# Query loads by head group, another bank for an early product, and rearranged norm splits and last batches in a four-layer kernel on one core

## The chip, the core and the metric

The kernel runs on one core of a Trainium2 chip. The metric is the device time of one launch in microseconds (us). The time before is the median of three runs, 422.68 us (421.71 to 422.83).

The core has five engines that work from queues of their own: TensorE (PE, the matrix products, with PEld for loading their fixed operand), VectorE (DVE), ScalarE (ACT), GpSimd (POOL) and SyncE (SP), which here only issues DMA transfers. The engines wait for each other through counted semaphores.

## The reference, cut to what matters

There are 8 batches of 128 tokens x 512 channels, `x`, and a context `ctx` of the same shape. Four layers are added to `x` in turn:

```python
# L0 attention: per batch and group of 64 channels, att is one number
t, p, g = Wt @ ln(x), Wp @ ctx, Wg @ ctx           # rows of x, p, g are channels here
att = sum(p_group * g_group)
y = Wz_group @ (att * t)_group
x = x + ln(x) + ((y - mean(y)) / sqrt(var(y) + eps)) * gn_w + gn_b     # group norm
# L0 dense: blocks of weights with a scale each
x = x + ln(x) @ (weight_q * fp8_scales).T + bias
# L1 attention: 16 query heads, 4 key and value heads, width 96
h = concat(ctx, ln(x))                             # 256 rows
q, k, v = ln(x) @ Wq.T, h @ Wk.T, h @ Wv.T
x = x + softmax(q k / sqrt(96)) v @ Wo.T
# L1 dense: 8-bit fake quantisation of rows and columns, 16-bit of the bias
q8(a) = round(clip(a / s, -127, 127)) * s,  s = max|a| / 127, or 1 where that is 0
x = x + q8(q8(ln(x)) @ q8(kernel) + q16(bias))
```

## The kernel before

**Numbers.** Products of float32 are made in three passes: each operand is split into a high part and the rest (names ending in `_hi` and `_lo`), and `products` (L89) multiplies high by high (L96), high by low (L97) and low by high (L98). ACT mostly makes the high part and DVE or POOL subtracts it. The last dense layer multiplies small integers in bf16, in one pass.

**Order.** There is no scheduler. For each engine a block of straight code stands in the program; it first defines small functions and then calls them in a hand-written order. `unit` n of `project` is one block of 128 x 512 of keys, values or queries: first those of the context (`CTX_END`), then those of the normalised x (`KV_END`, `Q_END`), by two quads of batches. Results go through the slots `stage` and `stage_v` to DRAM (`spill`, to `q_scratch`, `k_scratch`, `v_scratch`), and come back batch by batch in the attention (`load_q`, `load_k`, `load_v`).

**First part.** Between the units PE does the products of the first layer for four batches (`p_product`, `g_product`, `z`), and two tiny products, `group_sums` and `deviation_sums`, which sum the group norm's statistics over channels. Around these two DVE computes `group_moments` and `group_variance`; POOL takes the root (`group_root`, L463); DVE multiplies it with `att_w` to `gn_s` and makes the shift `gn_t` (`group_affine`, L934). `first_sum` (L946) then adds the scaled product of two batches to the rows `xs`. `x1_statistics` measures these sums, POOL takes the next root (`ln_root`), ACT makes normalised rows (`normalise`), PE turns them (`turn`), ACT and DVE split the result (`turned_high`, `turned_low`), and `ffn` is the product of the L0 dense layer. `second_sum` adds it. The same follows for rows `"l"`, the normalised x of the second attention. Weights of the queries come in six parts (`query_weights`); ACT and POOL split them (`high`, `low`). `small_all` is a strip of tiny statistics tiles.

**Attention.** A loop runs over j = 4 b + g, batch b and group g of four heads. In step j PE makes the scores of j + 2 (`head_scores`), turns the probabilities of j (`prob_transpose`, L1486), multiplies one group of batch b - 1 with the output weights (`merge`, L1513 to 1515), and multiplies the turned probabilities of j - 1 with the values (`attend`, L96 to 98). ACT makes exponentials (L690), POOL scales them (`scale_probs`, L506), ACT and DVE split the result of `attend` to `o_t` (L706, L1078). Three small DMAs per group, `move` (L351), rearrange `o_t` for `merge`. Batches b - 2 and b - 3 go through the last dense layer meanwhile: statistics and quantisation on DVE, `dense_transpose` (L1546) and `dense` (L1558) on PE, the output's quantisation on POOL and ACT. `quant_scale` (L1034) computes a scale from the largest absolute value in four small steps.

**SP's queue in the attention.** All loads and moves are issued by SP, in one order. For batch b the key load stands behind the moves of step j = 4 b - 7, and behind it the query load, whose one DMA covers the 1.5 MB of all 16 heads; the moves of the next group come after it. PE waits for the one semaphore `qt_in` before the scores of group 0.

**PSUM banks.** The scores have four banks, the turned probabilities two (`PT_BANK`), the products with values one (`PV_BANK`), the merge one (`WO_BANK`). Since all `attend` use one bank, `attend(j)` waits for `o_lo` of j - 1, DVE's subtraction.

**Last batches.** After the loop PE does `last_merge(7, 0..3)` in two halves of columns, with `dense_transpose(6)` and `dense(6)` in between, then `dense_transpose(7)` and `dense(7)`. DVE adds the residual (`last_residual`), normalises, and quantises the rows (`quantise_in`: scale, round, subtract the rounding constant, in three passes); ACT copies the turned rows (`quantised`, L709). The output of batch 6 is completed on DVE (`late_scale`, `late_clip`, `late_out`) ahead of the product of batch 7, which ends the kernel in `last_out`. `keep_running` (L1337) is a run of products of no use, there only at the start.

## Time and profile before

| | |
|---|---|
| median of 3 runs | 422.68 us (421.71 to 422.83) |
| profiled execution, whole time | 423.92 us |
| its span in the trace | 422.1 us |
| busy: PE | 394.2 us (93%) |
| busy: PEld | 324.9 us (77%) |
| busy: DVE | 270.5 us (64%) |
| busy: ACT | 206.9 us (49%) |
| busy: POOL | 173.1 us (41%) |
| mean granted clock of PE | 0.973 |
| moved by DMA | 78.40 MB, mean 186 GB/s |

An engine counts as busy while an instruction of it runs; waiting is not busy. A wait is shown as idle time with the engine, tile and line that ended it. The granted clock is a share of full speed: 1.00 is PE's higher level of 2.4 GHz, 0.50 the lower of 1.2 GHz. The span is the traced part of the profiled execution; the 1.8 us between the span and the whole time lie outside the trace. The profiled execution took 1.24 us longer than the median of the plain runs.

### The profile page before, as it was taken

How to read it: one execution, taken by the hardware profiler on the slowest of the kernel's cores; microseconds unless marked ns; L12 is line 12 of the kernel's file. 1: busy time of each engine (PE TensorE's matmuls, PEld its weight loads, DVE VectorE, ACT ScalarE, POOL GpSimd, SP SyncE). 2: the span in 40 equal slices, each digit the busy share in tenths (PEclk: the TensorE clock that was granted, in tenths of full speed). 3: DMA queues.
4: the chain of work that ended last, by engine and by line, in shares of the span. 5: the costliest groups of instructions: out<-in, count | busy, mean ns of one | idle time of the engine just before them, and what ended most of it. 6: DMA issues, size and time to landing. Idle time of an engine off the chain costs nothing.

```text
span 422.1 us, 6234 instructions
## 1 busy us (share of the span) xinstructions
PE 394.2 (93%) x2091; PEld 324.9 (77%) x2098; DVE 270.5 (64%) x542; ACT 206.9 (49%) x512; POOL 173.1 (41%) x155
## 2 busy tenths in 40 slices
PE   8998999997999999999989799999999999999931
PEld 6667787686888878888878688888788887888820
DVE  2678956547454377424476357688687778868875
ACT  4663555643314324353677345655566466655211
POOL 0497662936300000183353123354546455554310
PEclk9998999999999999999999699999999999999985
DMA  7999634142544999899849446482937559320201
GB/s 272 392 394 416 221 110 166 60 119 105 175 149 136 299 400 294 235 340 319 256 175 225 110 110 143 142 194 91 225 91 204 145 170 215 93 62 18 79 26 50
DMA packets 43263, 78.40 MB, mean 186 GB/s; under 512 B 4320, under 2 KB 28896, under 8 KB 41568
## 3 DMA queue, kind: packets, MB, share of 16 engines
q1 hardware_dynamic: 42656, 76.83, 59.6%
q10 hardware_dynamic: 576, 1.18, 0.8%
q8 instruction: 17, 0.28, 0.3%
q14 instruction: 14, 0.11, 0.1%
HBM read 45.48 MB, written 29.36 MB: 177 GB/s over the span
## 4 chain that ended last, share of the span: by engine, by line
PE 76%; DVE 11%; DMA 5%; ACT 3%; issue 2%; SPq 1%; POOL 1%; DVEq 0%; ACTq 0%; POOLq 0%
PE psum L96 14%; PE psum L98 14%; PE psum L97 14%; PE psum L1486 6%; PE psum L1513 4%; PE psum L1515 4%; PE psum L1514 4%; DMA q_t<-q_scratch 3%; PE psum L1399 2%; DMA hid_raw<-in_ctx_quads 2%; PE psum L1401 2%; PE psum L1400 2%; PE psum L1364 2%; PE psum L1558 1%; PE psum L1387 1%
## 5 line engine op out<-in xcount | busy, mean ns | idle before, releaser
L506 POOL TENSOR_TENSOR probs<-probs,small_all 128x1024 f32<-128x1024 f32 x32 | 60.7, 1896 | 87.0 <-DVE small_all L1066 87.0
L690 ACT ACTIVATE probs<-psum,small_all 128x256 f32<-128x256 f32 x128 | 59.3, 485 | 3.3 <-DVE small_all L1059 3.3
L699 ACT CAST p_t<-psum 128x512 fp32r<-128x512 f32 x64 | 34.5, 591 | 41.9 <-PE psum L1486 41.9
L1078 DVE TENSOR_TENSOR o_t<-psum,o_t 96x512 fp32r<-96x512 f32 x32 | 22.0, 686 | 43.0 <-ACT o_t L706 42.8
L989 DVE SCALAR_TENSOR_TENSOR stage<-psum,stage 128x512 fp32r<-128x512 f32 x24 | 16.6, 692 | 42.5 <-ACT stage L659 42.5
L1059 DVE TENSOR_REDUCE small_all<-psum 128x4 f32<-128x1024 f32 x32 | 38.8, 1213 | 6.2 <-PE psum L98 5.6
L1071 DVE TENSOR_TENSOR p_t<-psum,p_t 128x512 fp32r<-128x512 f32 x64 | 40.9, 679 | 0.5 <-ACT p_t L699 0.4
L96 PE MATMUL psum<-k_t,q_t 96*128 96x256 f32 x128 | 38.2, 298 | 2.6 <-DMA q_t<-q_scratch 2.6
L96 PE MATMUL psum<-hid_hi,q_hi 128*128 128x512 f32 x96 | 38.0, 396 | 1.8 <-DVE stage_v L982 1.8
L659 ACT ACTIVATE stage<-psum 128x512 fp32r<-128x512 f32 x24 | 14.4, 599 | 50.5 <-PE psum L98 47.6
L98 PE MATMUL psum<-hid_hi,q_lo 128*128 128x512 f32 x96 | 37.5, 390 | 0.0
L97 PE MATMUL psum<-hid_lo,q_hi 128*128 128x512 f32 x96 | 37.4, 390 | 0.0
L97 PE MATMUL psum<-k_t,q_t 96*128 96x256 f32 x128 | 36.7, 287 | 0.0
L98 PE MATMUL psum<-k_t,q_t 96*128 96x256 f32 x128 | 36.6, 286 | 0.0
L1513 PE MATMUL psum<-o_w_hi,o_t 128*128 128x512 f32 x84 | 36.0, 429 | 0.0
L706 ACT CAST o_t<-psum 96x512 fp32r<-96x512 f32 x32 | 18.6, 582 | 31.8 <-PE psum L98 31.7
L1486 PE MATMUL psum<-consts_sb,probs 128*128 128x128 f32 x256 | 34.1, 277 | 0.0
L1515 PE MATMUL psum<-o_w_hi,o_t 128*128 128x512 f32 x84 | 33.3, 397 | 0.0
L1514 PE MATMUL psum<-o_w_lo,o_t 128*128 128x512 f32 x84 | 33.2, 395 | 0.0
L487 POOL TENSOR_TENSOR o_w_lo<-o_raw,o_w_hi 128x1024 fp32r<-128x1024 f32 x6 | 14.4, 2400 | 45.6 <-ACT o_w_hi L683 45.6
L1486 PEld LDWEIGHTS psum<-consts_sb,probs 128*128 128x128 f32 x256 | 29.6, 143 | 0.5 <-issue 0.2
L96 PEld LDWEIGHTS psum<-k_t,q_t 96*128 96x128 f32 x128 | 24.7, 193 | 4.9 <-DMA q_t<-q_scratch 3.0
(176 smaller groups left out, 1004.8 us busy)
## 6 DMA issues: line engine op xcount, KB each, us to landing
q_t<-q_scratch SPq DMA_DIRECT2D x8, 1536.0 KB, 12.5
q_scratch<-stage SPq DMA_DIRECT2D x24, 384.0 KB, 6.4
v_scratch<-stage_v SPq DMA_DIRECT2D x16, 384.0 KB, 3.1
k_t<-k_scratch SPq DMA_DIRECT2D x8, 768.0 KB, 6.1
val<-v_scratch SPq DMA_DIRECT2D x8, 768.0 KB, 4.5
k_scratch<-stage SPq DMA_DIRECT2D x12, 384.0 KB, 3.4
q_raw<-in_w_q SPq DMA_DIRECT2D x6, 512.0 KB, 7.8
q_scratch<-stage SPq DMA_DIRECT2D x24, 128.0 KB, 7.1
```

What stands on the lines that cost most here:

```text
L96: nc.tensor.matmul(out, lh, rh, start=(i == 0), stop=False)
L97: nc.tensor.matmul(out, lh, rl, start=False, stop=False)
L98: last = nc.tensor.matmul(out, ll, rh, start=False, stop=(i == n - 1))
L506: nc.gpsimd.tensor_tensor(probs[j % 3][:], probs[j % 3][:], rinv[j % 2][:].unsqueeze(2).to_broadcast([P, G, 2 * P]), ALU.mult)\
L690: ins = nc.scalar.activation(probs[j % 3][:, h, :], scores(j)[:, h, :], ACT.Exp, bias=neg_max[j % 2][:, h:h + 1], accum_out=rsum[j % 2][:, ...
L699: nc.scalar.copy(p_t[j % 2][:, HI, c, :], bank(PT_BANK[c])).then_inc(pt_hi, 1)
L1059: nc.vector.tensor_reduce(neg_max[j % 2][:], scores(j), AX.X, ALU.max, negate=True)\
L1071: nc.vector.tensor_tensor(p_t[j % 2][:, LO, c, :], bank(PT_BANK[c]), p_t[j % 2][:, HI, c, :].bitcast(F32), ALU.subtract).then_inc(pt_lo, 1)
L1486: ins = nc.tensor.transpose(psum[:, PT_BANK[c], h * P:(h + 1) * P], probs[j % 3][:, h, c * P:(c + 1) * P], ident)
L1513: nc.tensor.matmul(bank(WO_BANK), oh, wh, start=first, stop=False)
L1514: nc.tensor.matmul(bank(WO_BANK), oh, wl, start=False, stop=False)
L1515: ins = nc.tensor.matmul(bank(WO_BANK), ol, wh, start=False, stop=last)
```

## The change

It has nine parts, A to I, in one edit.

- **A.** The constants and key weight part 2 are loaded from SP's queue, behind the context, no longer from ACT's.
- **B.** The key and value weights and the query weights share six semaphores.
- **C.** `load_q` issues four DMAs of 384 KB, one per group of heads, each with a semaphore; `head_scores` waits for the group it needs.
- **D.** `attend(1)` writes to `WO_BANK`. So `attend(1)` does not wait for `o_lo`, `attend(2)` waits for the first `o_lo` only, and the first `merge` waits for the second.
- **E.** The product `gn_s` moves from DVE to POOL, behind the root. What is left of `group_affine`, now `group_shift`, moves behind `first_sum` and `x1_statistics`. PE does units 5 and 6 between `group_sums` and `deviation_sums` for the first quad, not unit 5 alone; DVE copies one value unit ahead of `group_variance` (first quad) or of `first_sum` (second quad).
- **F.** The order of splits, biases and normalisations changes on POOL, ACT and DVE; for batches 5 to 7 `ffn(b - 1)` comes ahead of `turn("x", b)` on PE.
- **G.** `quant_scale` takes three steps after the maximum instead of four: a maximum with a tiny number takes the place of the test for zero.
- **H.** Batch 7 is quantised in two passes (`last_quantised`), and the clip is made on the turned rows by DVE (`late_turned`), which takes the place of ACT's copy. Its product is scaled in place in PSUM. The clip of batch 6 moves to POOL (`last_clip`), its bias ahead of `late_out(5)`, and its output behind `late_scale(7)`.
- **I.** PE does `dense(6)` after three of the six parts of `last_merge(7, 2)`, and 15 products of `keep_running` ahead of `dense_transpose(7)`.

```diff
+TINY = 2.0 ** -126
...
         def pv_bank(j):
+            if j == 1:
+                return WO_BANK
             return PV_BANK if j < HEADS - 1 else S_BANK[1]
...
-                    sp.dma_start(q_t[b % 2][:].bitcast(F32), q_dram[b]).then_inc(qt_in[b % 2], 16)
+                    for g in range(KV):
+                        sp.dma_start(q_t[b % 2][:, g].bitcast(F32), q_dram[b][:, g]).then_inc(qt_in[b % 2][g], 16)
...
                 for u in range(KC):
                     context_in(u)
+                sp.dma_start(consts_sb[:], consts).then_inc(const_in, 16)
                 rows_in(cs, ctx, 0, c_in)
+                sp.dma_start(chunk(kv_raw, 2, KV_UNIT), chunk(w_kv, 2, KV_UNIT)).then_inc(w_in[2], 16)
                 rows_in(xs, x, 0, x_in)
...
-                    nc.gpsimd.tensor_tensor(gn_t[:, at], var_eps[:, at], minus_half[:], ALU.pow).then_inc(gn_root, 1)
+                    s.done(nc.gpsimd.tensor_tensor(gn_t[:, at], var_eps[:, at], minus_half[:], ALU.pow))
+                    s.settle()
+                    nc.gpsimd.tensor_tensor(gn_s[:, at], gn_t[:, at], att_w[:, at], ALU.mult).then_inc(gn_root, 1)
...
+                def last_clip(b):
+                    pool.wait_ge(rounded, 2)
+                    nc.gpsimd.tensor_scalar(yout[b % 2][:], yout[b % 2][:], MAGIC + BOUND8, MAGIC - BOUND8,
+                                            ALU.min, ALU.max).then_inc(clipped, 1)
...
                 group_root(0)
-                dense_low(0, 2)
+                dense_low(0, 1)
                 ln_root(0, ln1_mv, ln1_rstd)
-                dense_low(2, 3)
+                dense_low(1, 3)
...
                 sums(4, B)
-                low(q_split, q_raw, q_hi, q_lo, 2, 5)
+                low(q_split, q_raw, q_hi, q_lo, 3, Q_UNITS)
                 group_root(1)
                 ln_root(2, ln1_mv, ln1_rstd)
-                low(q_split, q_raw, q_hi, q_lo, 5, Q_UNITS)
...
-                def group_affine(i):
+                def group_shift(i):
...
-                    s.done(nc.vector.scalar_tensor_tensor(gn_s[:, at], gn_t[:, at], 1.0, att_w[:, at], ALU.mult, ALU.mult))
-                    s.settle()
...
-                    st.done(nc.vector.tensor_scalar(one[0], one[0], 1.0 / bound, None, ALU.mult))
-                    st.settle()
-                    st.done(nc.vector.scalar_tensor_tensor(one[1], one[0], 0.0, one[0], ALU.is_equal, ALU.add))
+                    st.done(nc.vector.tensor_scalar(one[1], one[0], 1.0 / bound, TINY, ALU.mult, ALU.max))
...
+                def last_quantised(b):
+                    v.wait_ge(f_scale, b + 1)
+                    fs.done(nc.vector.tensor_scalar(work[:], work[:], small[b % 2][:, 2:3], MAGIC, ALU.mult, ALU.add))
+                    fs.settle()
+                    v.wait_ge(xqt_mm, b)
+                    nc.vector.tensor_scalar(xq[:], work[:], MAGIC, None, ALU.subtract).then_inc(xq_done, 1)
+
+                def late_turned(b):
+
+                    v.wait_ge(xqt_mm, b + 1)
+                    nc.vector.tensor_scalar(xq_t[:].rearrange("p k t -> p (k t)"), bank(turn_bank(b)).bitcast(BF16)[:, 0:D],
+                                            BOUND8, -BOUND8, ALU.min, ALU.max).then_inc(xqt_out, 1)
...
+                projected(5, 6)
                 group_variance(0)
-                projected(5, 6)
-                group_affine(0)
                 first_sum(0)
                 x1_statistics(0)
-                projected(6, CTX_END[0])
+                group_shift(0)
+                projected(6, CTX_END[0] + 1)
                 first_sum(1)
+                projected(CTX_END[0] + 1, CTX_END[0] + 2)
                 x1_statistics(1)
-                projected(CTX_END[0], CTX_END[0] + 1)
-                x_statistics(2)
-                projected(CTX_END[0] + 1, CTX_END[0] + 2)
                 projected(CTX_END[0] + 2, CTX_END[0] + 3)
                 turned_low("x", 0, 2)
-                x_statistics(3)
+                x_statistics(2)
...
                 group_variance(1)
-                group_affine(1)
+                projected(CTX_END[1] + 3, CTX_END[1] + 4)
                 first_sum(2)
                 x1_statistics(2)
-                projected(CTX_END[1] + 3, CTX_END[1] + 4)
+                group_shift(1)
+                projected(CTX_END[1] + 4, CTX_END[1] + 5)
...
                 for b in range(4, B):
                     projected(KV_END[0] + b - 4, KV_END[0] + b - 3)
-                    turned_low("x", b, b + 1)
                     if b >= 5:
                         second_sum(b - 1, b)
+                    turned_low("x", b, b + 1)
...
                 late_clip(B - 3)
+                late_biased(B - 2)
                 late_out(B - 3)
-                late_biased(B - 2)
                 last_residual(B - 1)
                 dense_centred(B - 1)
                 dense_scale(B - 1)
-                quantise_in(B - 1)
+                last_quantised(B - 1)
+                late_turned(B - 1)
                 late_scale(B - 2)
-                late_clip(B - 2)
-                late_out(B - 2)
                 dense_scaled(B - 1)
                 late_biased(B - 1)
                 late_scale(B - 1)
+                late_out(B - 2)
                 last_out(B - 1)
...
                     b, g = divmod(j, KV)
+                    pe.wait_ge(qt_in[b % 2][g], 16 * (b // 2 + 1))
                     if g == 0:
-                        pe.wait_ge(qt_in[b % 2], 16 * (b // 2 + 1))
...
-                    if 1 <= j < HEADS - 1:
-                        pe.wait_ge(o_lo, j)
+                    if 2 <= j < HEADS - 1:
+                        pe.wait_ge(o_lo, j if j > 2 else 1)
...
                         pe.wait_ge(o_split[LO], O_UNITS)
+                        pe.wait_ge(o_lo, 2)
...
                 group_sums(0)
-                project(5, 6)
+                project(5, 7)
                 deviation_sums(0)
-                project(6, CTX_END[0] + 3)
+                project(7, CTX_END[0] + 3)
...
                     project(KV_END[0] + b - 4, KV_END[0] + b - 3)
-                    turn("x", b)
                     if b >= 5:
                         ffn(b - 1)
+                    turn("x", b)
...
-                last_merge(B - 1, 2)
+                last_merge(B - 1, 2, 0, 3)
                 dense(B - 2, HEADS - 1)
+                last_merge(B - 1, 2, 3, 6)
                 last_merge(B - 1, 3)
+                keep_running(15)
                 dense_transpose(B - 1, HEADS - 1)
```

DVE's order at the first group norm, before: L928 and L931 are the variance, L938 `gn_s`, L940 and L943 shift and bias, L952 the first sum, L837 the statistics.

```order
L928 SCALAR_TENSOR_TENSOR small_all<-psum,small_all 128x4
L931 SCALAR_TENSOR_TENSOR small_all<-small_all,k_ones 128x4
L982 TENSOR_TENSOR stage_v_82<-psum,stage_v_82 128x384
L938 SCALAR_TENSOR_TENSOR small_all<-small_all 128x4
L940 SCALAR_TENSOR_TENSOR small_all<-small_all 128x4
L943 SCALAR_TENSOR_TENSOR small_all<-small_all,consts_sb,k_ones 128x4
L952 SCALAR_TENSOR_TENSOR xs<-z_sb,small_all,xs 128x512 x2
L837 BN_STATS stats<-xs 128x6 x2
```

DVE's order at the same place, after (lines of the changed kernel):

```order
L991 TENSOR_TENSOR stage_v_82<-psum,stage_v_82 128x384
L939 SCALAR_TENSOR_TENSOR small_all<-psum,small_all 128x4
L942 SCALAR_TENSOR_TENSOR small_all<-small_all,k_ones 128x4
L961 SCALAR_TENSOR_TENSOR xs<-z_sb,small_all,xs 128x512 x2
L848 BN_STATS stats<-xs 128x6 x2
L856 BN_AGGR mv<-stats 128x2 x2
L860 SCALAR_TENSOR_TENSOR small_all<-mv,k_ones 128x2
L861 SCALAR_TENSOR_TENSOR small_all<-mv,k_ones 128x2
L949 SCALAR_TENSOR_TENSOR small_all<-small_all 128x4
L952 SCALAR_TENSOR_TENSOR small_all<-small_all,consts_sb,k_ones 128x4
```

The value copy moved ahead of the variance, the `gn_s` step is gone from DVE, and shift and bias moved behind the statistics.

SP's queue at the query load of batch 2, before: moves of `o_t`, the key load, the query load, the next moves.

```order
L351 DMA o_t_115<-o_t_115 32x2x128 x6
L326 DMA k_t_97<-k_scratch 96x2048
L317 DMA q_t_95<-q_scratch 96x4096
L351 DMA o_t_115<-o_t_115 32x2x128 x6
L351 DMA o_t_116<-o_t_116 32x2x128 x3
```

SP's queue at the same place, after:

```order
L356 DMA o_t_115<-o_t_115 32x2x128 x6
L331 DMA k_t_97<-k_scratch 96x2048
L322 DMA q_t_95<-q_scratch 96x1024 x4
L356 DMA o_t_115<-o_t_115 32x2x128 x6
L356 DMA o_t_116<-o_t_116 32x2x128 x3
```

Nothing changed place; the one load became four, all ahead of the same moves.

DVE's order in the tail, from the rounding of batch 7's rows on, before: L1117 to L1123 make `xq`, L1037 to L1043 the scale of batch 6's output, L1148 and L1153 its clip and output, L1130 the scaling of batch 7's product.

```order
L1117 TENSOR_SCALAR work<-work,small_all 128x512
L1119 TENSOR_SCALAR work<-work 128x512
L1123 TENSOR_SCALAR xq<-work 128x512
L1037 TENSOR_REDUCE small_all<-yout_111 128x1
L1039 TENSOR_SCALAR small_all<-small_all 128x1
L1041 SCALAR_TENSOR_TENSOR small_all<-small_all 128x1
L1043 RECIPROCAL small_all<-small_all 128x1
L1148 TENSOR_SCALAR yout_111<-yout_111 128x512
L1153 SCALAR_TENSOR_TENSOR x2c_108<-yout_111,small_all,x2c_108 128x512
L1130 SCALAR_TENSOR_TENSOR yout_112<-psum,small_all,kernel_scale 128x512
```

DVE's order at the same place, after:

```order
L1134 TENSOR_SCALAR work<-work,small_all 128x512
L1137 TENSOR_SCALAR xq<-work 128x512
L1142 TENSOR_SCALAR xq_t<-psum 128x512
L1046 TENSOR_REDUCE small_all<-yout_111 128x1
L1048 TENSOR_SCALAR small_all<-small_all 128x1
L1050 RECIPROCAL small_all<-small_all 128x1
L1151 SCALAR_TENSOR_TENSOR psum<-psum,small_all,kernel_scale 128x512
```

One pass and one small step are gone, the copy of the turned rows came to DVE, and clip and output of batch 6 are no longer between the scale and batch 7's product; the output stands behind batch 7's scale now.

## Rows read from the trace of the kernel before

**Rows 1.** Waits of PE: engine, tile, line, releaser; total us, count, longest.

```profile
PE psum L96 <- DMA q_t<-q_scratch: 2.6, 1, 2.6
PE psum L96 <- DVE stage_v L982: 2.5, 2, 1.8
PE psum L1380 <- DVE small_all L918: 1.8, 1, 1.8
PE psum L96 <- DVE o_t L1078: 1.6, 2, 1.1
```

**Rows 2.** Windows: stretch, length, busy PE, PEld, DVE, ACT, POOL; clock, DMA share, GB/s.

```profile
37.20:40.60 3.40, 3.40 (x13) 3.40 (x12) 2.76 (x4) 0.21 (x2) 3.18 (x3) 0.52 1.04 423
...
150.00:208.00 58.00, 57.41 (x282) 48.65 (x281) 28.09 (x44) 23.57 (x51) 16.73 (x8) 1.00 0.95 308
...
224.00:226.00 2.00, 2.00 (x10) 1.61 (x9) 2.00 (x5) 1.15 (x5) 1.61 (x1) 1.00 1.09 303
226.00:232.00 6.00, 6.00 (x38) 5.11 (x37) 3.80 (x7) 4.66 (x18) 2.18 (x2) 1.00 1.03 239
...
235.70:242.00 6.30, 6.24 (x25) 5.85 (x26) 2.61 (x3) 2.15 (x7) 0.88 (x1) 0.50 0.43 142
```

**Rows 3.** Timeline of the tail: start us, us, engine, line; [wait, releaser].

```profile
399.05 0.36 PE L1532 MATMUL psum<-o_w_hi,o_t 128*128 128x256 f32 x1
...
401.17 0.28 PE L1534 MATMUL psum<-o_w_hi,o_t 128*128 128x256 f32 x1
...
404.24 0.75 DVE L1153 SCALAR_TENSOR_TENSOR x2c<-yout,small_all,x2c 128x512 f32<-128x512 f32 x1 [0.79 <-ACT yout L723]
...
408.88 0.16 DVE L1041 SCALAR_TENSOR_TENSOR small_all<-small_all 128x1 f32<-128x1 f32 x1
...
409.79 0.43 DVE L1119 TENSOR_SCALAR work<-work 128x512 f32<-128x512 f32 x1
...
410.74 0.61 PE L1546 MATMUL psum<-ident,xq 128*128 128x128 bf16 x4 [6.27 <-DVE xq L1123]
...
412.02 1.89 PE L1558 MATMUL psum<-kernel_q,xq_t 128*128 128x512 bf16 x4 [0.68 <-ACT xq_t L713]
...
418.93 0.69 DVE L1166 TENSOR_TENSOR x2c<-yout,x2c 128x512 f32<-128x512 f32 x1
```

**Rows 4.** Timeline at the first group norm and the first L0 dense product.

```profile
37.42 1.02 POOL L467 TENSOR_TENSOR small_all<-small_all 128x4 f32<-128x4 f32 x1 [1.13 <-DVE small_all L931]
...
38.48 1.23 DVE L938 SCALAR_TENSOR_TENSOR small_all<-small_all 128x4 f32<-128x4 f32 x1 [0.60 <-POOL small_all L467]
...
41.30 1.42 DVE L952 SCALAR_TENSOR_TENSOR xs<-z_sb,small_all,xs 128x512 f32<-128x512 f32 x2
...
48.76 1.28 DVE L837 BATCH_NORM_STATS2 stats<-xs 128x6 f32<-128x512 f32 x2
...
52.70 0.50 PE L1399 MATMUL psum<-ffn_hi,ln_t 128*128 128x512 f32 x1 [0.83 <-DVE ln_t L974]
```

**Rows 5.** Timeline at the start of the attention.

```profile
215.68 0.45 PE L96 MATMUL psum<-p_t,val 128*96 128x512 f32 x1 [1.11 <-DVE o_t L1078]
215.70 1.90 POOL L506 TENSOR_TENSOR probs<-probs,small_all 128x1024 f32<-128x1024 f32 x1 [2.45 <-DVE small_all L1066]
...
218.54 1.04 PE L1486 MATMUL psum<-consts_sb,probs 128*128 128x128 f32 x8
```

**Rows 6.** Chain that ended last: start us, us, what.

```profile
222.45 13.27 DMA q_t<-q_scratch
...
263.49 0.88 PE psum L1486 x8
```

**Rows 7.** Tile `o_t`, 214 to 262 us: its DMAs.

```profile
DMA to landing us min/median/max: 1.8/3.1/11.7
```

**Rows 8.** Tile `q_t`, 214 to 262 us: its DMAs.

```profile
L317 SPq DMA_DIRECT2D q_t<-q_scratch x2: 424/424/424, 222.4 to 248.6; - x2
DMA to landing us min/median/max: 12.6/12.9/13.3
```

More of the change, by code:

```diff
@@ L278, in query_weights @@
                     for u in range(first, last):
-                        sp.dma_start(chunk(q_raw, u), chunk(w_q, u)).then_inc(q_in[u], 16)
+                        sp.dma_start(chunk(q_raw, u), chunk(w_q, u)).then_inc(w_in[u], 16)
                 def spill(first, last):
@@ L583, in _, with high @@
                             quantise_out(b - 3)
-                for b in (B - 2, B - 1):
-                    dense_root(b)
-                    dense_scale(b)
+                dense_root(B - 2)
+                dense_scale(B - 2)
+                dense_root(B - 1)
+                dense_scale(B - 1)
+                last_clip(B - 2)
             @block.scalar
             def _(act):
-                def high(split, arrived, raw, dst, first, last, unit=UNIT):
+                def high(split, arrived, landed, raw, dst, first, last, unit=UNIT):
                     for u in range(first, last):
-                        act.wait_ge(arrived[u], 16)
+                        act.wait_ge(arrived[u], landed)
                         nc.scalar.copy(chunk(dst, u, unit), chunk(raw, u, unit)).then_inc(split[HI], 1)
@@ L724, in out_whole @@
                         .then_inc(whole, 1)
-                act.dma_start(chunk(kv_raw, 0, KV_UNIT), chunk(w_kv, 0, KV_UNIT)).then_inc(kv_in[0], 16)
-                for u in range(1, K_UNITS):
-                    act.dma_start(chunk(kv_raw, u, KV_UNIT), chunk(w_kv, u, KV_UNIT)).then_inc(kv_in[u], 16)
-                act.dma_start(consts_sb[:], consts).then_inc(const_in, 16)
-                high(kv_split, kv_in, kv_raw, kv_hi, 0, 1, KV_UNIT)
+                act.dma_start(chunk(kv_raw, 0, KV_UNIT), chunk(w_kv, 0, KV_UNIT)).then_inc(w_in[0], 16)
+                act.dma_start(chunk(kv_raw, 1, KV_UNIT), chunk(w_kv, 1, KV_UNIT)).then_inc(w_in[1], 16)
+                high(kv_split, w_in, 16, kv_raw, kv_hi, 0, 1, KV_UNIT)
                 context_high(0, KC)
-                high(kv_split, kv_in, kv_raw, kv_hi, 1, K_UNITS, KV_UNIT)
+                high(kv_split, w_in, 16, kv_raw, kv_hi, 1, K_UNITS, KV_UNIT)
                 act.wait_ge(wzt_mm, 1)
@@ L737, in _ @@
                 z_copy(0, 2)
-                high(kv_split, kv_in, kv_raw, kv_hi, K_UNITS, KV_UNITS, KV_UNIT)
+                high(kv_split, w_in, 16, kv_raw, kv_hi, K_UNITS, KV_UNITS, KV_UNIT)
                 projected(2, 3)
@@ L772, in _ @@
                 turned_high("l", 2, 4)
-                high(q_split, q_in, q_raw, q_hi, 3, 4)
+                high(q_split, w_in, 32, q_raw, q_hi, 4, 5)
                 z_copy(4, 6)
@@ L1129, in dense_scaled @@
                         v.wait_ge(out_done, b - 1)
-                    nc.vector.scalar_tensor_tensor(yout[b % 2][:], bank(dense_bank(b)), small[b % 2][:, 3:4],
+                    out = yout[b % 2][:] if b < B - 1 else bank(dense_bank(b))
+                    nc.vector.scalar_tensor_tensor(out, bank(dense_bank(b)), small[b % 2][:, 3:4],
                                                    kernel_scale[:], ALU.mult, ALU.mult).then_inc(y_scaled, 1)
@@ L1138, in late_biased @@
                     v.wait_ge(y_scaled, b + 1)
-                    fs.done(nc.vector.tensor_tensor(yout[b % 2][:], yout[b % 2][:], bias_q[:], ALU.add))
+                    scaled_rows = yout[b % 2][:] if b < B - 1 else bank(dense_bank(b))
+                    fs.done(nc.vector.tensor_tensor(yout[b % 2][:], scaled_rows, bias_q[:], ALU.add))
                 def late_scale(b):
@@ L1202, in _ @@
                 second_sum(0, 1)
+                x_statistics(3)
                 projected(CTX_END[0] + 4, CTX_END[0] + 5)
@@ L1517, in merge, with last_merge @@
                         ins.then_inc(wo_mm, 1)
-                def last_merge(b, g):
+                def last_merge(b, g, start=0, end=6):
                     if g == 0:
@@ L1525, in last_merge @@
                         [(c, n) for n in range(2) for c in range(3)]
-                    for c, n in order:
+                    for c, n in order[start:end]:
                         pe.wait_ge(moved[g][c], 16 * (b + 1))
```

36 lines of the change are left out of this document (18 added, 18 removed).

## The prediction

> **What bounds the kernel now.** I read first who waited for whom on TensorE (PE), then the stretches around those waits, then the chain. PE is the engine that sets the pace: its waits behind other engines are few and can be listed [rows 1]. The list says where an edit can gain anything: 2.6 us behind one load of `q_t`, 2.5 us in two waits behind `stage_v` of VectorE (DVE), 1.8 us behind the deviation sums of the group norm, 1.6 us in two waits behind `o_t`. Beside a wait stands a second price: after the 2.6 us wait the granted clock is 0.50 for the next 6.3 us [rows 2], the lower of its two levels, so that half of 6.3 us, 3.15 us, is lost on top. In the tail PE idles 6.27 us, and the four products of `dense` behind it take 1.89 us at that level [rows 3]. One more wait, of 0.83 us, stands before the first dense product of L0 [rows 4]. Everywhere else PE is full, so work saved on DVE, ScalarE (ACT) or GpSimd (POOL) counts only where it shortens one of these waits, or after PE's last product, where DVE is the chain.
>
> The sum is made against the profiled run, 423.92 us (span 422.1). The median of the three plain runs is 1.24 us lower, and I carry that difference over unchanged.
>
> **The start** (consts and key chunk 2 moved to SP's queue behind the context). All of this is the same bytes ahead of the first x rows, whose statistics feed the chain that PE meets next. I count 0, between -0.3 and 0.3: unit 0 may end a little sooner, but the key and value splits behind x do not move.
>
> **Group norm of batches 0 to 3.** Before, POOL's root starts at 37.42, DVE then does the gn_s product itself in 1.23 us, and the first sum starts at 41.30 [rows 4]. Now POOL multiplies, and shift and bias come after the statistics; a value copy of about 0.55 us goes ahead of the variance, which delays the root by 0.25 us. Root 1.02 and a small product of about 0.25 us put the first sum at 39.0, which is 2.3 us sooner. Behind it the statistics of x rows 4 and 5, which start at 48.76 (1.28 us and some 0.5 us of small steps), no longer stand ahead of the `turned_low` that releases the product at 52.70 [rows 4]: 1.8 us more. The two steps of group_shift come back in at about 0.6 us. That is 3.5 us; some overlap with POOL's splits costs 0.2: I take **3.3 us**. PE itself can be ready some 4.3 us sooner: with one more unit between the group's sums and the deviation sums the wait of 1.8 us [rows 1] is filled with work, the 0.83 us go, and so does the low clock behind the first, 3.4 us at 0.52 [rows 2], which lost 1.7. So DVE stays the later of the two by about 1 us, and 4.3 is the bound from above. From below I take 2.1: POOL's dense_low now runs under the first sum, and the 128x4 step of 1.23 us [rows 4] shows what a small DVE step can take beside POOL.
> The Trainium skill (SBUF — State Buffer, "Who interferes with whom") says that a DVE instruction with two inputs in SBUF and a GpSimd one that reads SBUF hold a shared port alone, and that the later one waits in full. By that rule the moved steps pay once or twice what the 1.23 us step paid. The trace agrees for that step; it is the rival of the smaller group-norm gain below.
>
> **Group norm of batches 4 to 7.** PE's two waits here end with the copies `stage_v` [rows 1], the longer one of 1.8 us right before the first query unit. Those copies stood behind sums and statistics on DVE; now one more copy goes ahead of each sum. The q weights' last split moves ahead of the root on POOL, so it isn't late next. Gain **2.5 us**, between 0.8 (the longer wait finds another releaser) and 2.5. Swapping `ffn` and `turn`, and `second_sum` and `turned_low`, is counted at nothing: PE does not wait there, and each has a whole unit of PE work as cover.
>
> **First products with values.** `attend(1)` waited 1.11 us for the DVE subtraction of head group 0, since both use one bank [rows 5]; with another bank neither it nor `attend(2)` waits. But PE then meets POOL: the scaling that starts at 215.70 ends at 217.60, and the transposes that need it ran at 218.54 [rows 5]. So the gain is 218.54 - 217.6, **0.9 us**, between 0 and 1.6. The other steps of that loop, ACT and DVE, do not depend on the bank.
>
> **The load of q.** The chain shows the load for batch 2 issued at 222.45 and 13.27 us under way [rows 6]; PE stands 2.6 us. Four loads by group let the first scores start with a quarter. The 16 KB rows of q move at 239 GB/s, the 8 KB rows of k just before at 303 [rows 2]. Even at 239 the first 0.39 MB take 1.65 us behind k, so they are there near 229. PE got the whole load at 235.7 and comes 2.6 + 0.9 us sooner, near 232.2. The other three are needed 5.8 us apart. So the 2.6 us go, and with them the 3.15 us at the low clock: **5.7 us**. What is late next: the moves of `o_t` for group 2 are queued behind the four loads on SP's queue. One of them took 11.7 us to land [rows 7], issued right behind the q load. PE would ask for it some 2.3 us after the scores begin, near 234.4; at today's rate it is there near 236, a wait of 1.5 us. At the rate of the 8 KB rows it lands near 233. I take the second, since 4 KB rows are nearer to 8 KB than to 16 KB, and keep 1.2 us (1.5 us of wait, low clock as before) as the lower end.
> The Trainium skill (DMA: Bandwidth & Descriptors, "Bandwidth") speaks against such a split: it asks for transfers of at least 1 MiB. A q load of 1.5 MB becomes four of 0.39 MB. By that rule the rate falls rather than rises; no run here shows it yet, and it is the slow rival below.
>
> **The last batches.** Three products per half and column block: 18 take from 399.05 to 401.17 [rows 3], so `dense(6)` comes 1.1 us sooner when it is put after nine of them; PE's last product ends as before. DVE waited 0.79 us for ACT before 404.24 [rows 3], and the bias add of 0.69 us (priced by the add at 418.93 [rows 3]) is now put into that gap. Together 1.8, capped at 1.65 by PE's last half. Ahead of `xq` one small step of 0.2 us and one pass of 0.46 us with its gap disappear [rows 3]. So `xq` is ready 2.3 us sooner, near 408.4. Then keep_running: 15 products fill PE for about 3.2 us from 404.5, leaving 0.7 us idle instead of 6.27, so transposes and `dense` should run at the high level: 0.2 and 0.85 us. DVE makes the copy of `xq_t` in about 0.6 us, as ACT did. After it DVE does late_scale(6), 1.1 us, beside the products. The output of batch 6 is not saved but moved: 0.72 us of it stand ahead of last_out. From `xq` to the end were 8.9 us; now 0.45 + 0.6 + 1.1 + 0.72 + 0.72 + 1.1 + 0.72 + 2.2 = 7.6, so 1.3 less. With the 2.3 it makes 3.6; I take **3.5 us**, between 1.5 and 4. Without the high clock it is 2.5. In the other batches the shorter scale computation is hidden under PE and counts nothing.
>
> **Sum.** 3.3 + 2.5 + 0.9 + 5.7 + 3.5 = 15.9 us. 423.92 - 15.9 = 408.0, and 1.24 lower for the median: **406.8 us**.
>
> **The rivals.**
> *The wait moves to the merge* (chance 0.17). If q's rows keep 239 GB/s, PE stands 1.5 us before the third merge and the low clock comes all the same. For it: the 11.7 us of the move [rows 7]. Against: smaller rows moved faster. The q term is 1.2, the sum 11.4, the time 411.3.
> *Ports and clock take a part* (0.17). DVE waits for POOL in the first group norm (2.1 instead of 3.3), and PE idles long enough before `xq` or before the first dense product to fall to the low level (tail 2.5). Sum 13.7, time 409.0. For it the 1.23 us of a 128x4 step, against it that POOL has nothing to do when the shift comes.
> *The early gain is lost to DMA* (0.08). From 150 to 208 the DMA engines are 0.95 busy [rows 2]. If the spills and the output weights cannot come sooner, PE waits there for what it won before, 5.8 us: sum 10.1, time 412.6. Against: nearly all of these transfers are issued behind PE's own units, so they start sooner as well.
> *Slower* (0.04). The split loads move slower than one. In every batch the moves of group 2 stand behind the load. For batch 3 it is issued at 248.6 and lands some 12.6 us later [rows 8], near 261.2; the merge that needs the moves comes after the transposes of 263.49 [rows 6], with some 2.9 us to spare. From a load slower by 2.9 us on, which is a loss of nearly a third of the rate (1.57 MB at 239 GB/s are 6.6 us), PE waits in each of six batches. At half the rate that is 6.6 - 2.9 = 3.7 us of wait and 3.15 us of low clock each time, 41 us in all, against a gain of 10.2: 453 us.
> *It does not do what it says*: an order that leaves every wait where it is, the time within 0.3% of before, about what a measurement of this kernel can tell from no change (0.02).
>
> **How the numbers follow.** Forecast 0.52 (its own spread 405 to 409), the rivals 0.17, 0.17, 0.08, 0.04, 0.02. Range: all upper bounds together (4.3, 2.5, 1.6, 5.7, 4 and 0.3 at the start) make 18.4, so 404.3, and 0.4 for the measurement goes below; above it must take in the merge and the DMA rival with a little lost elsewhere, 413.5. That leaves out some 0.1 to 0.2. Faster 0.94, same 0.02, slower 0.04.
>
> **What would show it.** In the profile after: no PE wait on `q_t`, `o_t`, `stage_v` or the deviation sums; a PE wait of about 1 us before the first dense product; a granted clock of 1.00 from the start of the attention to its end; the first merge product of batch 0's group 2 without a wait on `o_t`; the four products of the last `dense` in about 1.1 us; DVE without a gap over 0.6 us after the last residual. The prediction is wrong if the low clock still comes in the attention, if PE waits between 120 and 200, or if each of the four q loads takes as long as the whole one.

## The result and the profile after

| | before | after |
|---|---|---|
| median | 422.19 us (421.45 to 422.83, 4 runs) | 410.55 us (409.91 to 411.75, 4 runs) |
| profiled execution, its span | 423.92, 422.1 us | 410.99, 409.2 us |
| mean granted clock | 0.973 | 0.993 |

The ratio is 0.9733 (95% interval 0.969 to 0.9777). The forecast was 406.8 us, range 403.9 to 413.5, with 405 to 409 for the likeliest case by itself. The time lies in the range and outside the narrower spread. The profiled execution is 12.93 us shorter, not 15.9.

To see where, I compare when PE reaches the same products in the two traces. The rows of before that stand ahead already ([rows 3, 4]) are not repeated. Timeline of PE before, then after (start us, us):

```profile
212.10 0.28 PE L96 MATMUL psum<-k_t,q_t 96*128 96x256 f32 x1
...
225.86 0.39 PE L96 MATMUL psum<-p_t,val 128*96 128x512 f32 x1
...
243.18 0.40 PE L96 MATMUL psum<-p_t,val 128*96 128x512 f32 x1
...
404.19 0.28 PE L1534 MATMUL psum<-o_w_hi,o_t 128*128 128x256 f32 x1
```

```profile
51.82 0.50 PE L1422 MATMUL psum<-ffn_hi,ln_t 128*128 128x512 f32 x1 [1.29 <-DVE ln_t L983]
...
208.99 0.28 PE L97 MATMUL psum<-k_t,q_t 96*128 96x256 f32 x1
...
221.89 0.39 PE L97 MATMUL psum<-p_t,val 128*96 128x512 f32 x1
...
234.14 0.39 PE L97 MATMUL psum<-p_t,val 128*96 128x512 f32 x1
...
395.14 0.28 PE L1558 MATMUL psum<-o_w_hi,o_t 128*128 128x256 f32 x1
```

| stretch up to | before | after | gain in it | forecast |
|---|---|---|---|---|
| first L0 dense product (start, first group norm) | 52.70 | 51.82 | 0.9 | 3.3 |
| first scores behind `attend(0)` (second group norm) | 212.10 | 208.99 | 2.2 | 2.5 |
| `attend` ahead of batch 2 (bank) | 225.86 | 221.89 | 0.9 | 0.9 |
| `attend` behind the third merge (q load) | 243.18 | 234.14 | 5.1 | 5.7 |
| last merge product | 404.19 | 395.14 | 0.0 | 0 |
| end of the span (tail) | 422.1 | 409.2 | 3.9 | 3.5 |

Most of one term is missing, the first group norm. The waits of PE after (they answer to [rows 1]) say the same:

```profile
PE psum L1422 <- DVE ln_t L983: 1.8, 2, 1.3
PE psum L97 <- DVE stage_v L991: 1.5, 1, 1.5
...
PE psum L1509 <- POOL probs L515: 0.7, 2, 0.4
...
PE psum L1537 <- DMA o_t<-o_t: 0.4, 1, 0.4
```

The waits for the deviation sums, for `q_t` and for the subtraction of `o_t` are gone. In the first part PE now waits 1.5 us for a value copy that stands behind the first sum on DVE, and 1.3 us instead of 0.83 before the first dense product. The second of the two waits for `ln_t` is new as well, before another L0 dense product:

```profile
106.06 0.50 PE L1422 MATMUL psum<-ffn_hi,ln_t 128*128 128x512 f32 x1 [0.55 <-DVE ln_t L983]
```

The timeline at the first group norm, which answers to [rows 4]:

```profile
38.04 1.02 POOL L474 TENSOR_TENSOR small_all<-small_all 128x4 f32<-128x4 f32 x1 [1.24 <-DVE small_all L942]
39.15 0.20 POOL L476 TENSOR_TENSOR small_all<-small_all 128x4 f32<-128x4 f32 x1
39.30 1.29 POOL L510 TENSOR_TENSOR ffn_lo<-ffn_sb,ffn_hi 128x512 fp32r<-128x512 f32 x1
...
39.45 2.35 DVE L961 SCALAR_TENSOR_TENSOR xs<-z_sb,small_all,xs 128x512 f32<-128x512 f32 x2 [1.48 <-POOL small_all L476]
...
44.67 3.00 POOL L510 TENSOR_TENSOR ffn_lo<-ffn_sb,ffn_hi 128x512 fp32r<-128x512 f32 x2
...
44.98 3.24 DVE L961 SCALAR_TENSOR_TENSOR xs<-z_sb,small_all,xs 128x512 f32<-128x512 f32 x2
```

The first sum starts 1.85 us sooner than before (39.45 for 41.30), but the same two instructions take 2.35 us instead of 1.42, and those of the second sum 3.24 us. Each time a `dense_low` of POOL began just before.

In the attention the windows after (columns as in [rows 2]) show the clock at 1.00 where it was 0.50, and the chain shows what is now late there:

```profile
226.00:228.00 2.00, 2.00 (x10) 1.56 (x10) 1.84 (x3) 1.74 (x7) 1.51 (x1) 1.00 1.02 248
...
229.00:235.40 6.40, 5.97 (x36) 4.95 (x36) 3.19 (x5) 3.49 (x11) 1.90 (x1) 1.00 0.56 146
```

```profile
221.89 10.02 DMA o_t<-o_t
```

The tail after, against [rows 3]:

```profile
398.87 0.43 DVE L1137 TENSOR_SCALAR xq<-work 128x512 bf16<-128x512 f32 x1
399.35 0.40 PE L1570 MATMUL psum<-ident,xq 128*128 128x128 bf16 x4 [0.58 <-DVE xq L1137]
399.79 0.42 DVE L1142 TENSOR_SCALAR xq_t<-psum 128x512 bf16<-128x512 bf16 x1 [0.49 <-PE psum L1570]
...
400.27 1.04 PE L1582 MATMUL psum<-kernel_q,xq_t 128*128 128x512 bf16 x4 [0.52 <-DVE xq_t L1142]
...
406.00 0.69 DVE L1188 TENSOR_TENSOR x2c<-yout,x2c 128x512 f32<-128x512 f32 x1
```

The idle time before the transposes is 0.58 us instead of 6.27, they take 0.40 for 0.61 us, and the four products 1.04 for 1.89 us.

### The profile page after: what moved, and what is told of

The parts are those of the page before. It is cut to its first block, busy times and chain, and to the rows that moved or that the text cites. A ratio compares the mean times of both kernels' runs of the same rounds, so it can differ in the third digit from the quotient of the medians.

```text
span 409.2 us, 6328 instructions
## 1 busy us (share of the span) xinstructions
PE 392.9 (96%) x2128; PEld 323.9 (79%) x2128; DVE 267.7 (65%) x522; ACT 206.2 (50%) x511; POOL 174.1 (43%) x158
## 4 chain that ended last, share of the span: by engine, by line
PE 77%; DVE 12%; DMA 4%; ACT 3%; issue 2%; SPq 1%; POOL 1%; DVEq 0%; ACTq 0%
PE psum L97 14%; PE psum L99 14%; PE psum L98 14%; PE psum L1509 6%; PE psum L1537 5%; PE psum L1539 4%; PE psum L1538 4%; DMA o_t<-o_t 2%; DVE xs L961 2%; PE psum L1422 2%; PE psum L1424 2%; PE psum L1423 2%; PE psum L1582 2%; PE psum L1379 2%; PE psum L1387 2%; PE psum L1374 2%
## 5 line engine op out<-in xcount | busy, mean ns | idle before, releaser
L97 PE MATMUL psum<-k_t,q_t 96*128 96x256 f32 x128 | 37.5, 293 | 0.0
L98 PE MATMUL psum<-k_t,q_t 96*128 96x256 f32 x128 | 36.2, 282 | 0.0
L99 PE MATMUL psum<-k_t,q_t 96*128 96x256 f32 x128 | 36.1, 282 | 0.0
L1509 PEld LDWEIGHTS psum<-consts_sb,probs 128*128 128x128 f32 x256 | 28.7, 140 | 1.6 <-POOL probs L515 1.1
L705 ACT ACTIVATION_READ_ACCUMULATOR probs<-psum,small_all 128x1 f32 x128 | 27.5, 215 | 0.0
```

The source lines that it names most:

```text
L97: nc.tensor.matmul(out, lh, rh, start=(i == 0), stop=False)
L98: nc.tensor.matmul(out, lh, rl, start=False, stop=False)
L99: last = nc.tensor.matmul(out, ll, rh, start=False, stop=(i == n - 1))
L705: ins = nc.scalar.activation(probs[j % 3][:, h, :], scores(j)[:, h, :], ACT.Exp, bias=neg_max[j % 2][:, h:h + 1], accum_out=rsum[j % 2][:, ...
L1509: ins = nc.tensor.transpose(psum[:, PT_BANK[c], h * P:(h + 1) * P], probs[j % 3][:, h, c * P:(c + 1) * P], ident)
```

## The experiments

Unless said otherwise each is the changed kernel with one edit; its own time is 410.55 us (409.91 to 411.75), and 410.36 (410.19 to 411.13) in a repeat below. The first four ran on one chip, the next four on a second, the last four on a third, so a difference of a few tenths of a microsecond decides little by itself.

**The first sums without `dense_low` beside them.** POOL waits for DVE's step count at the end of each sum.

```diff
+                pool.wait_ge(step, 17)
                 dense_low(0, 1)
                 ln_root(0, ln1_mv, ln1_rstd)
+                pool.wait_ge(step, 24)
                 dense_low(1, 3)
```

> The changed kernel, with one thing added: POOL waits for the end of DVE's first sum before its first dense_low product, and for the end of the second before the next two. Theory (sums and dense_low hold each other up): the first sums, 2.35 and 3.24 us in the changed kernel's trace, take 1.42 and 1.40 us again as before; DVE is 2.8 us sooner at the first dense product of L0, PE's waits of 1.49 and 1.29 us nearly go, and the time falls from 410.55 by about 2.3 us, to 408.2. Rival (the sums are long for another reason, such as the root that comes 0.6 us later): they stay at 2.35 and 3.24 us and the time is 410.5, or 1 us more where the weights' low parts come late.

Measured: 408.13 us (407.86 to 408.52). Its timeline:

```profile
39.24 1.42 DVE L963 SCALAR_TENSOR_TENSOR xs<-z_sb,small_all,xs 128x512 f32<-128x512 f32 x2 [1.48 <-POOL small_all L476]
40.74 1.29 POOL L510 TENSOR_TENSOR ffn_lo<-ffn_sb,ffn_hi 128x512 fp32r<-128x512 f32 x1 [1.60 <-DVE xs L963]
...
43.38 0.50 PE L97 MATMUL psum<-hid_hi,kv_hi 128*128 128x512 f32 x1 [0.55 <-DVE stage_v L993]
43.84 1.41 DVE L963 SCALAR_TENSOR_TENSOR xs<-z_sb,small_all,xs 128x512 f32<-128x512 f32 x2
45.33 2.53 POOL L510 TENSOR_TENSOR ffn_lo<-ffn_sb,ffn_hi 128x512 fp32r<-128x512 f32 x2 [1.75 <-DVE xs L963]
...
49.32 0.50 PE L1424 MATMUL psum<-ffn_hi,ln_t 128*128 128x512 f32 x1
```

The sums take 1.42 and 1.41 us again, two `dense_low` 2.53 us for 3.00, and the first dense product starts at 49.32, which is 3.4 us sooner than before. PE's wait for the value copy is 0.55 us instead of 1.49, and the one before the first dense product is gone. The root comes as late as in the changed kernel (the sum starts at 39.24), so the rival is out.

**Part A undone.**

```diff
-                sp.dma_start(consts_sb[:], consts).then_inc(const_in, 16)
-                sp.dma_start(chunk(kv_raw, 2, KV_UNIT), chunk(w_kv, 2, KV_UNIT)).then_inc(w_in[2], 16)
+                act.dma_start(chunk(kv_raw, 2, KV_UNIT), chunk(w_kv, 2, KV_UNIT)).then_inc(w_in[2], 16)
+                act.dma_start(consts_sb[:], consts).then_inc(const_in, 16)
```

> The changed kernel with part A undone: constants and key chunk 2 on ACT's queue again. Theory (A makes the first x rows late): the first statistics start at 12.7 instead of 13.3 us, PE's idle 0.71 us before the first value unit goes, DVE's first group norm starts 0.5 us sooner, and the time falls by 0.5 us to 410.05. Rival (the prediction's count of 0): within 0.3 us of 410.55, since the later statistics are hidden.

Measured: 410.01 us (409.86 to 410.37), 0.35 to 0.54 us less, with overlapping runs. Its trace, then that of the repeat of the changed kernel:

```profile
12.91 1.29 DVE L848 BATCH_NORM_STATS2 stats<-xs 128x6 f32<-128x512 f32 x2 [1.74 <-DMA xs<-in_x]
...
51.55 0.50 PE L1422 MATMUL psum<-ffn_hi,ln_t 128*128 128x512 f32 x1 [1.30 <-DVE ln_t L983]
```

```profile
13.14 1.29 DVE L848 BATCH_NORM_STATS2 stats<-xs 128x6 f32<-128x512 f32 x2 [3.03 <-DMA xs<-in_x]
...
51.62 0.50 PE L1422 MATMUL psum<-ffn_hi,ln_t 128*128 128x512 f32 x1 [1.28 <-DVE ln_t L983]
```

The time alone would fit my theory, the traces do not. About half of the late start that I saw (13.34 us) was that one execution, and the first dense product, through which the gain would have to pass, differs by 0.07 us from the repeat. The prediction's 0 is not contradicted; that A costs a few tenths of a microsecond is not ruled out.

**One load of q again.**

```diff
-                    for g in range(KV):
-                        sp.dma_start(q_t[b % 2][:, g].bitcast(F32), q_dram[b][:, g]).then_inc(qt_in[b % 2][g], 16)
+                    sp.dma_start(q_t[b % 2][:].bitcast(F32), q_dram[b]).then_inc(qt_in[b % 2][0], 16)
...
-                    pe.wait_ge(qt_in[b % 2][g], 16 * (b // 2 + 1))
                     if g == 0:
+                        pe.wait_ge(qt_in[b % 2][0], 16 * (b // 2 + 1))
```

> The changed kernel with part C undone: one load of 1.5 MB per batch for q. Theory (wait and low clock): PE stands about 2.6 us before the scores of batch 2, the granted clock is 0.50 for about 6.3 us behind it, and the time rises by 5.1 us to 415.6. Rival (the low clock has another cause, or the wait is now hidden since PE's work ahead of it changed): only the wait comes back, 2.2 to 2.6 us, 413.0; or nothing, 410.5.

Measured: 415.18 us (415.09 to 415.47), 4.6 more. Wait list and windows:

```profile
PE psum L97 <- DMA q_t<-q_scratch: 3.2, 1, 3.2
```

```profile
232.00:233.00 1.00, 0.88 (x7) 0.88 (x8) 0.00 (x0) 0.00 (x0) 0.29 (x1) 1.00 0.26 65
233.00:234.00 1.00, 1.00 (x7) 1.00 (x7) 0.00 (x0) 0.00 (x0) 0.00 (x0) 0.55 0.62 168
...
235.00:236.00 1.00, 1.00 (x6) 1.00 (x5) 0.76 (x2) 0.58 (x1) 0.00 (x0) 0.50 0.74 307
236.00:237.00 1.00, 1.00 (x4) 0.82 (x4) 0.83 (x2) 0.97 (x4) 0.00 (x0) 0.74 0.09 37
```

Wait and low clock both come back. The wait is longer than before (3.2 us), and the low stretch shorter, about 3.4 us instead of 6.3: the price of the clock is not a constant.

**The common bank again (part D undone).**

```diff
-            if j == 1:
-                return WO_BANK
...
-                    if 2 <= j < HEADS - 1:
-                        pe.wait_ge(o_lo, j if j > 2 else 1)
+                    if 1 <= j < HEADS - 1:
+                        pe.wait_ge(o_lo, j)
```

> The changed kernel with part D undone: attend(1) in the common bank, behind the subtraction of head group 0. Theory: PE waits 1.1 us before attend(1) and 0.45 us before attend(2), the waits of 0.27 and 0.43 us for POOL's scaling go, and the time rises by 0.8 us to 411.4. Rival (POOL's scaling or the later q load sets the pace there anyway): the time stays within 0.3 us of 410.55.

Measured: 411.05 us (410.88 to 411.07), 0.5 to 0.7 more. The waits:

```profile
PE psum L97 <- DVE o_t L1083: 1.5, 2, 1.1
```

The waits are those of before, and the two waits for POOL's scaling (0.7 us) are gone in their place, as reckoned. The times alone do not show it: these runs lie within those of the changed kernel.

**The value copies behind the sums of batches 4 to 7.** The three `projected` calls stand where they stood; the rest of E and F stays.

```diff
-                projected(CTX_END[1] + 3, CTX_END[1] + 4)
                 first_sum(2)
                 x1_statistics(2)
                 group_shift(1)
-                projected(CTX_END[1] + 4, CTX_END[1] + 5)
+                projected(CTX_END[1] + 3, CTX_END[1] + 4)
                 first_sum(3)
                 x1_statistics(3)
-                projected(CTX_END[1] + 5, CTX_END[1] + 6)
+                projected(CTX_END[1] + 4, CTX_END[1] + 6)
```

> The changed kernel, but in the group norm of batches 4 to 7 the value copies stand behind the sums on DVE again, as before; gn_s stays on POOL and the query splits stay early. Theory (the copies' place is what released PE): the wait for a value copy before the first query unit comes back with 1 to 2 us, the time rises by 1.5 us to 412.0. Rival (gn_s on POOL or the earlier splits are the cause): no wait over 0.4 us, the time within 0.3 us of 410.55.

Measured: 412.04 us (411.57 to 412.56), 1.5 to 1.7 more. PE's timeline there:

```profile
98.27 0.45 PE L97 MATMUL psum<-kv_hi,hid_hi 128*128 128x384 f32 x1 [0.76 <-DVE stage_v L991]
...
101.93 0.50 PE L97 MATMUL psum<-hid_hi,q_hi 128*128 128x512 f32 x1 [1.30 <-DVE stage_v L991]
```

So most of the second group norm's gain is the place of the copies. The two waits make 2.1 us, and in return the new wait of 0.55 us at the later dense product is gone here, which leaves the 1.5. The rest of the 2.2 us wasn't separated.

**Without keep_running ahead of the last transposes.**

```diff
-                keep_running(15)
```

> The changed kernel without the 15 products of keep_running ahead of the last transposes. Theory (idle PE falls to the low clock): PE is idle for about 4.1 us, the granted clock is 0.50 at the last product, the four transposes take 0.61 instead of 0.40 us and the four products 1.89 instead of 1.04 us, and the time rises by 1.05 us to 411.6. Rival (4.1 us are too short for that here): the durations stay and the time is 410.5.

Measured: 411.66 us (411.11 to 412.06), 1.1 to 1.3 more. PE at the end:

```profile
398.38 0.61 PE L1570 MATMUL psum<-ident,xq 128*128 128x128 bf16 x4 [3.94 <-DVE xq L1137]
399.51 1.89 PE L1582 MATMUL psum<-kernel_q,xq_t 128*128 128x512 bf16 x4 [0.52 <-DVE xq_t L1142]
```

The durations are those of the low level: 0.21 and 0.85 us longer, as expected.

**Two loads of q, and the late half behind the moves.**

```diff
-                    for g in range(KV):
-                        sp.dma_start(q_t[b % 2][:, g].bitcast(F32), q_dram[b][:, g]).then_inc(qt_in[b % 2][g], 16)
+                    for g in range(0, KV, 2):
+                        sp.dma_start(q_t[b % 2][:, g:g + 2].bitcast(F32), q_dram[b][:, g:g + 2])\
+                            .then_inc(qt_in[b % 2][g], 16)
...
-                    pe.wait_ge(qt_in[b % 2][g], 16 * (b // 2 + 1))
+                    pe.wait_ge(qt_in[b % 2][g // 2 * 2], 16 * (b // 2 + 1))
```

> The changed kernel with two q loads of 768 KB per batch (rows of 8 KB) instead of four of 384 KB (rows of 4 KB). Theory (the row's size does not set the rate beside k's load; what counts is that a first part comes early): no wait for q, rate 220 to 260 GB/s as in the changed kernel, the wait of 0.43 us for the moves behind the load stays, time within 0.3 us of 410.55. Rival (the prediction's: 8 KB rows move at 303 GB/s): the load ends 2 us sooner, the wait of 0.43 us goes, 410.1.

```diff
-                            load_q(b + 2)
+                            load_q(b + 2, 0, 2)
+                        if g == 3 and b + 2 < B:
+                            load_q(b + 2, 2, KV)
```

> The changed kernel, with the q loads of head groups 2 and 3 issued behind the next moves of o_t instead of ahead of them. Theory (the moves wait in the queue behind the whole load): the move that took 10.0 us to land lands within 6 us, PE's wait of 0.43 us before the third merge goes, and the time falls by 0.4 us to 410.1. Rival (the moves wait for bandwidth whatever the order, or the late half of q comes late): the wait stays, or PE waits for q of group 2, 410.5 to 413.

Measured: 410.89 us (409.97 to 411.23) and 410.03 us (409.83 to 410.21). The first is no different from the changed kernel, the second 0.3 to 0.5 us less, as expected, but again with overlapping runs. With 8 KB rows the load moves at 262 to 274 GB/s, not at 303; in the second kernel the slowest move of `o_t` lands after 6.5 us instead of 10.0:

```profile
222.00:224.00 2.00, 2.00 (x15) 1.76 (x14) 1.12 (x2) 2.00 (x9) 0.78 (x1) 1.00 1.01 274
...
226.00:228.00 2.00, 2.00 (x11) 1.51 (x10) 1.46 (x3) 1.72 (x8) 1.13 (x1) 1.00 0.99 262
```

```profile
DMA to landing us min/median/max: 1.8/2.0/6.5
```

Neither trace has a wait for `o_t`, so the wait of 0.43 us tells them apart no further. What the traces show is that 8 KB rows of q do not reach 303 GB/s, and that the queue's order sets the landing of the moves.

**Parts of the change on the kernel before.** B and C alone (four loads), and G, H and I alone (the last batches), made of the same lines as in the diff ahead.

> The kernel before with parts B and C alone (four q loads per batch, shared weight semaphores). Theory (the q term stands by itself: 2.6 us of wait and 3.15 us of low clock): no PE wait for q_t, granted clock 1.00 from 224 to 244 us of the trace, 5.1 to 5.7 us less than the kernel before on the same chip. Rival (it pays only together with the other parts, which bring PE there earlier and the loads with it): less than 4 us, with a wait of over 1 us for q_t or o_t left.

> The kernel before with parts G, H and I alone (the last batches). Theory (the tail is a sum of its own, 3.8 us in the changed kernel's trace from PE's last merge product to the end): 3.8 us less than the kernel before on the same chip, the four last products in 1.04 us. Rival (part of these 3.8 us come from stages ahead of it): less than 3 us.

Measured on one chip, where the kernel before had a median of 421.04 us in 23 runs (419.06 to 424.32): 418.31 us with four loads, ratio 0.9925 (0.9896 to 0.9955), and 419.89 us with the new tail, ratio 0.9943 (0.9907 to 0.9979). That is 2.7 us (1.9 to 4.4) for the loads and 1.2 us for the tail, both less than I expected. The traces show the steps whole: with four loads no wait for q, and the clock stays at 1.00;

```profile
226.00:232.00 6.00, 6.00 (x38) 5.11 (x37) 3.92 (x7) 4.66 (x18) 2.29 (x2) 1.00 1.01 259
231.00:236.00 5.00, 5.00 (x33) 4.32 (x33) 2.41 (x5) 2.71 (x9) 1.21 (x1) 1.00 0.51 107
```

with the new tail, which keeps the whole load, PE waits 2.63 us for q, the low stretch behind it is 3.4 us long, and it is 14.0 us from PE's last merge product (402.66) to the end of the span (416.7), as after (14.1), where it was 17.9 before. What differs is how the runs spread. Nine of the ten with four loads lie between 418.08 and 418.39 us; the ten with the whole load and the new tail lie between 415.87 and 422.07. The kernel before spreads as widely, and the execution whose trace I worked from was near its upper end: 423.92 us with a granted clock of 0.973, which is also the lowest of the 23. So the plain runs confirm the tail only as a gain of 0.9 to 4 us.

**Both additions, and the changed kernel again**, on the same chip as these two.

> The changed kernel with both additions that gained: POOL's dense_low held back behind the first sums, and the q loads of groups 2 and 3 behind the next moves. Theory: the first is worth 2.3 us by the traces, the second 0 to 0.4 us, since the wait of 0.43 us for o_t is not in every trace: 407.5 to 408.2. Rival (the second has a price of its own, late q rows): above 408.5.

> The changed kernel itself, in the same call as the kernel with both additions. Theory (its profiled execution stood among its longer ones: PE's wait of 0.43 us for o_t and the start that was 0.25 us late come and go): median 410.0 to 410.6, and in this trace the first dense product of L0 at 51.5 and no wait for o_t, or a shorter one. Rival (both belong to it): 410.5, the wait of 0.43 us again, the first dense product at 51.8.

Measured: 408.01 us (407.71 to 408.15), ratio to before 0.9672 (0.9632 to 0.9711), and 410.36 us (410.19 to 411.13). The first is faster than both kernels, but against 408.13 of the held-back `dense_low` alone the late half of q adds nothing that can be measured. In the repeat PE does not wait for `o_t`, and its span is 408.5 us: the 0.43 us and some 0.2 us of the start belong to the first execution.

## Why the prediction was right or wrong

- **Start, 0 us.** Not contradicted: undoing A moves the first dense product by 0.07 us, and the time by a few tenths at most.
- **First group norm, 3.3 us.** Wrong, 0.9 us (1.1 in the repeat). The step that failed is "some overlap with POOL's splits costs 0.2", and with it the lower bound of 2.1. I saw that `dense_low` would now run under the first sum, and priced that by the 1.23 us of a 128x4 step. The price belongs to the work that meets: two sums of 1.42 us and three products of 1.29 us. The sums grew by 0.93 and 1.84 us. The wait of 1.5 us for `stage_v`, which the prediction said would not be there, follows from it: that copy stands behind the first sum. Without the overlap the term comes to 3.4 us, so the rest of it was sized rightly.
 The Trainium skill (SBUF — State Buffer, "Who interferes with whom") says that a DVE instruction with two inputs in SBUF and a GpSimd one that reads SBUF exclude each other. The trace agrees nearly: one behind the other, 1.42 and 1.29 us of work would take 2.71 us, and from POOL's start at 39.30 to the end of the first sum it is 2.50.
- **Second group norm, 2.5 us.** 2.2 us; the place of the copies is shown, with 1.5 us. The step "PE does not wait there", on the swap of `ffn` and `turn`, failed: the new wait of 0.55 us stands before an `ffn` that had none before, and it is more than the 0.3 us that are missing. Whether the swap or PE's earlier arrival brings it was not tested.
- **Bank, 0.9 us.** Right in the trace, 0.9 us; when undone the waits come back, and the median rises by 0.5 to 0.7 us.
- **q load, 5.7 us.** 5.1 us, and 5.6 us in the repeat (243.18 - 233.43 less 225.86 - 221.70). The step "at the rate of the 8 KB rows it lands near 233" failed: 4 KB rows moved at 248 GB/s (283 in the repeat), not at 303, and the move needed 10.0 us (9.7). On before's scale it landed at 231.9 + 3.1 = 235.0, between my two cases, so PE waited 0.43 us once and not at all in the repeat, and the clock did not fall.
 The Trainium skill (DMA: Bandwidth & Descriptors, "Bandwidth") asks for transfers of at least 1 MiB. The trace shows no loss of rate from the split: 248 GB/s for four loads of 0.39 MB, 239 for one of 1.57 MB [rows 2].
- **Low clock, 3.15 us of it.** The mechanism is shown by the single load put back; the size was that of one execution. There it was 6.3 us at half speed, in the other kernel some 3.4. By medians the split is worth 2.7 us on the kernel before and 4.6 to 4.8 on the changed one, so 5.7 was too much for the usual execution.
- **Tail, 3.5 us.** 3.9 us. The transposes of `xq` came 11.4 us sooner (410.74 [rows 3] to 399.35), 2.3 us beyond PE's last merge product as reckoned; from there to the start of the last add it was 1.5 us (418.93 [rows 3] to 406.00, 12.9 in all) instead of 1.3. The high clock is shown.
- **1.24 us carried over.** Wrong: after, the profiled execution was 0.44 us above its median. The difference is no constant of the measurement. Part of it probably stood in the stretch that the change removes: the low clock of 6.3 us instead of 3.4 is about 1.4 us by itself. That is an estimate from these traces; there is no second trace of the kernel before to show it.

The miss of 3.75 us is thus 2.4 us of the first group norm, 0.6 us of the q load and 0.3 of the second group norm, less 0.4 of the tail, which with rounding is the 3.0 us between 408.0 and 410.99, and 0.8 us of the carried difference. Of the rivals, the one on ports and clock came half true: the clock stayed high, but the sums alone cost more than its 1.2 us. The merge's wait was there and too short to matter, no gain was lost between 150 and 208 us, and no load was slow.

What stays open is why the kernel before spreads so much from run to run, and whether the whole load of q is the cause, while in the changed kernel with one load four runs lie within 0.4 us. Open with it is why the loads and the tail, alone on the kernel before, gain 3.9 us together by medians, where the traces give 9.0 for the same stretches.

## What to carry to other kernels

When a change brings a step forward, list what runs on the neighbouring engines at its new time, and price a meeting by the length of both pieces of work, not by a small step that once stood there. A tiny wait can hold back the work that has time and give the gain back: here three of POOL's splits, 2.4 us. Before summing, look whether the traced execution is a usual one, and keep its excess in the stretch where it arose.

## What the runs showed of the hardware that was not expected

A wait of PE of 2.6 to 3.2 us was followed by a low stretch of 6.3 us in one execution and about 3.4 us in two others, so that the same defect costs 1.7 or 3.15 us on top of the wait. In the kernel before a wait of 1.77 us, ended by DVE L918, was followed by 3.4 us at 0.52 [rows 2], and one of 1.75 us before the first query unit by no fall of the clock (1.00 in the window):

```profile
103.24 0.50 PE L96 MATMUL psum<-hid_hi,q_hi 128*128 128x512 f32 x1 [1.75 <-DVE stage_v L982]
...
104.50:108.00 3.50, 3.50 (x19) 2.89 (x18) 2.08 (x4) 2.65 (x6) 3.50 (x4) 1.00 0.42 161
```

So the length of a single wait did not decide it here. Beside each other, two sums of DVE and two splits of POOL both became longer, 3.24 for 1.40 us and 3.00 for 2.53 us.
